# Layer norm scaling and casts on GpSimd, the position convolution on TensorE

## What was changed

The scaling of both layer norms (48 tiles each) goes from VectorE to GpSimd and is done in two halves of three tiles, each as soon as its statistics are there; the second layer norm's first half has a place twelve steps ahead of the second. The casts of the remainders of q and k to bf16 go from VectorE to GpSimd. The position convolution, three operations over 746 columns on ScalarE and VectorE, becomes for each quarter of the columns three products of TensorE with diagonal matrices of the taps, summed in PSUM, and one copy with bias by ScalarE. The residual with its bias is one operation of GpSimd instead of six. The jobs stand at new places, the last jobs of a batch (o_cols, out) stand in the main part of the batch after it, and the tables of unused products are new.

```diff
...
-HB_AT, STATS1_AT, AGGR1_AT, XN_AT = 0, 2, 4, 6
+HB_AT, STATS1_AT, AGGR1_AT = 0, 2, 4
 S_AT = tuple(10 + 4 * t for t in range(6))
 EXP_AT = tuple(12 + 4 * t for t in range(6))
 P_AT = tuple(13 + 4 * t for t in range(6))
 A_AT = tuple(16 + 4 * t for t in range(6))
 LN2_AT = tuple(18 + 4 * t for t in range(6))
-YN_AT, CONV_AT, QK_AT = 40, 42, 44
-PLACES = {(1, "F"): "h_rows0", (1, "G"): "h_rows1", (7, "F"): "xn_cols0", (7, "G"): "xn_cols1",
-          (8, "F"): "q0", (9, "F"): "k0", (9, "G"): "k1", (11, "F"): "q1",
-          (41, "F"): "y_cols0", (42, "F"): "y_cols1", (44, "F"): "qh0", (45, "F"): "qh1", (45, "G"): "kh0",
-          (46, "F"): "kh1", (46, "G"): "v0", (47, "F"): "v1"}
+RESID_AT, QK_AT = 42, 44
+PLACES = {(1, "F"): "h_rows0", (1, "G"): "h_rows1", (6, "F"): "xn_cols0", (7, "F"): "xn_cols1",
+          (7, "G"): "q0", (8, "F"): "k0", (8, "G"): "k1", (9, "F"): "q1",
+          (34, "F"): "y_cols0", (36, "G"): "conv0", (38, "F"): "conv1", (40, "F"): "qh0", (40, "G"): "y_cols1",
+          (42, "F"): "conv2", (43, "F"): "kh0", (44, "F"): "conv3", (45, "F"): "qh1", (46, "F"): "kh1", (46, "G"): "v0"}
...
-END = {(27, "F"): "o_rows0", (31, "F"): "o_rows1", (43, "F"): "o_rows2", (55, "F"): "o_rows3",
-       (59, "F"): "o_cols0", (63, "F"): "o_cols1", (67, "F"): "out0", (71, "F"): "out1"}
-LAST_END = {(27, "F"): "o_rows0", (31, "F"): "o_rows1", (43, "F"): "o_rows2", (52, "F"): "o_rows3",
-            (54, "F"): "o_cols0", (54, "G"): "o_cols1", (56, "F"): "out0", (56, "G"): "out1"}
+END = {(27, "F"): "o_rows0", (31, "F"): "o_rows1", (43, "F"): "o_rows2", (55, "F"): "o_rows3"}
+AFTER = {(33, "F"): "o_cols0", (37, "G"): "o_cols1", (44, "F"): "out0", (44, "G"): "out1"}
+LAST_END = {(52, "F"): "o_rows3", (54, "F"): "o_cols0", (54, "G"): "o_cols1", (56, "F"): "out0", (56, "G"): "out1"}
...
-WARM_MID = {4: 1, 26: 2, 28: 2, 30: 2, 32: 2, 42: 2, 44: 4, 46: 2}
-WARM_ROWS = {0: 3, 4: 6, 8: 1, 32: 4, 36: 3, 40: 4, 44: 3}
-WARM_END = {4: 1, 8: 1, 12: 1, 16: 1, 20: 1, 24: 1, 32: 2, 34: 1, 40: 1, 42: 1, 44: 3, 46: 1}
-ALONE_MID = {4: 2, 6: 2, 8: 2, 10: 2, 12: 2, 14: 2, 16: 2, 18: 2, 20: 1, 22: 2, 24: 1, 26: 2, 28: 2, 30: 2, 32: 2, 34: 2, 36: 2, 38: 2, 40: 2, 42: 2, 44: 2}
+WARM_MID = {4: 1, 12: 2, 16: 2, 20: 2, 24: 2, 28: 2, 42: 2}
+WARM_ROWS = {0: 3, 4: 5, 8: 1, 32: 3, 36: 3, 40: 4, 44: 3}
+WARM_END = {4: 1, 8: 1, 12: 1, 16: 1, 20: 1, 24: 1, 42: 1}
...
+    QUARTERS = ((0, H2 // 2 + 1), (H2 // 2 + 1, H2 // 2), (H2, H2 // 2 + 1), (H2 + H2 // 2 + 1, H2 // 2))
...
+            for k, weight in enumerate((posw[:, 0:1], posw1[:], posw[:, 2:3])):
+                nc.gpsimd.tensor_scalar(taps[:, k, :], ident[:], weight, None, ALU.mult).then_inc(s_taps, 1)
...
             def front_ops(p, fb):
-                for ln, at in ((0, AGGR1_AT), (1, LN2_AT[-1])):
+                for ln, at, tiles in ((0, AGGR1_AT, range(3)), (0, AGGR1_AT, range(3, NT)),
+                                      (1, LN2_AT[2], range(3)), (1, LN2_AT[5], range(3, NT))):
                     if p == at:
 
-                        pool.wait_ge(s_lmv, NT * (2 * fb + ln + 1))
-                        apart(nc.gpsimd.tensor_scalar(ln_ve[:], ln_mv[:, :, 1], EPS, None, ALU.add)).then_inc(s_lve, 1)
-                        pool.wait_ge(s_lve, 2 * fb + ln + 1)
-                        nc.gpsimd.tensor_tensor(ln_pow[:], ln_ve[:], neg_half[:], ALU.pow).then_inc(s_lpow, 1)
-                        pool.wait_ge(s_lpow, 2 * fb + ln + 1)
-                        nc.gpsimd.tensor_tensor(ln_rstd[:], ln_pow[:], real[:], ALU.mult).then_inc(s_lrs, 1)
+                        done = 4 * fb + 2 * ln + tiles[0] // 3 + 1
+                        some = slice(tiles[0], tiles[-1] + 1)
+                        pool.wait_ge(s_lmv, NT * (2 * fb + ln) + tiles[-1] + 1)
+                        apart(nc.gpsimd.tensor_scalar(ln_ve[:, some], ln_mv[:, some, 1], EPS, None, ALU.add)
+                              ).then_inc(s_lve, 1)
+                        pool.wait_ge(s_lve, done)
+                        nc.gpsimd.tensor_tensor(ln_pow[:, some], ln_ve[:, some], neg_half[:, some], ALU.pow
+                                                ).then_inc(s_lpow, 1)
+                        pool.wait_ge(s_lpow, done)
+                        nc.gpsimd.tensor_tensor(ln_rstd[:, some], ln_pow[:, some], real[:, some], ALU.mult
+                                                ).then_inc(s_lrs, 1)
+                        pool.wait_ge(s_lrs, done)
+                        for t in tiles:
+                            nc.gpsimd.tensor_scalar((xn, yn)[ln][:, t, :], (h1, h2)[ln][:, t, :], ln_mv[:, t, 0:1],
+                                                    ln_rstd[:, t:t + 1], ALU.subtract, ALU.mult
+                                                    ).then_inc((s_xn, s_yn)[ln], 1)
...
-                if p == CONV_AT:
+                if p == RESID_AT:
 
                     pool.wait_ge(s_h2, NT * fb + NT)
-                    for t in range(NT):
-                        nc.gpsimd.tensor_tensor(hT[:, fb, P * t:P * (t + 1)], h2[:, t, :], wob_row[:], ALU.add
-                                                ).then_inc(s_resid, 1)
+                    nc.gpsimd.tensor_tensor(hT[:, fb, :].rearrange("p (t c) -> p t c", t=NT), h2[:],
+                                            wob_row[:].unsqueeze(1).broadcast_to([P, NT, P]), ALU.add
+                                            ).then_inc(s_resid, 1)
...
-            def last_parts(fb):
-                for w in range(2):
-
-                    pool.wait_ge(s_rem, 2 * fb + w + 1)
-                    pool.wait_ge(s_p2, 2 * fb + w + 1)
-                    parts_free(pool, w, 2, fb)
-                    nc.gpsimd.tensor_tensor(parts[:, w, 2, 0:N], rem[:, w, :], parts[:, w, 1, 0:N], ALU.subtract
-                                            ).then_inc(s_p3, 1)
+            def last_parts(w, fb):
+                pool.wait_ge(s_rem, 2 * fb + w + 1)
+                parts_free(pool, w, 1, fb)
+                nc.gpsimd.tensor_copy(parts[:, w, 1, 0:N], rem[:, w, :]).then_inc(s_p2, 1)
+                pool.wait_ge(s_p2, 2 * fb + w + 1)
+                parts_free(pool, w, 2, fb)
+                nc.gpsimd.tensor_tensor(parts[:, w, 2, 0:N], rem[:, w, :], parts[:, w, 1, 0:N], ALU.subtract
+                                        ).then_inc(s_p3, 1)
...
+                if front is not None and place(j) == QK_AT + 2:
+                    last_parts(0, front)
...
-                if b >= 0 and j == (58 if b == B - 1 else 72):
-
-                    copied(pool, "out1", b)
-                    pool.wait_ge(s_out, 32 * b + 16)
-                    for f in range(2):
-                        nc.gpsimd.tensor_tensor(res[:, 3 * f:3 * f + 3, :].rearrange("p t c -> p (t c)"),
-                                                proj[:, 3 * f:3 * f + 3, :].rearrange("p t c -> p (t c)"),
-                                                hT[:, b, 3 * P * f:3 * P * (f + 1)], ALU.add).then_inc(s_res, 1)
+                if b > 0 and j == 46:
+                    result(b - 1)
+                if b == B - 1 and j == 58:
+                    result(b)
...
+                elif kind == "conv":
+                    first, count = QUARTERS[half]
+                    for k in range(3):
+                        last = mm(bank[:, 0:count], taps[:, k, :], yT[:, first + k:first + k + count], k == 0, k == 2)
...
+                elif kind == "conv":
+                    first, count = QUARTERS[half]
+                    ins = nc.scalar.activation(y2T[:, first:first + count], bank[:, 0:count], ACT.Identity,
+                                               bias=vec[:, 5:6])
...
-                if p == CONV_AT:
-
-                    copied(act, "y_cols1", fb)
-                    nc.scalar.activation(y2a[:], yT[:, 1:N + 1], ACT.Identity, bias=vec[:, 5:6],
-                                         scale=posw1[:]).then_inc(s_y2a, 1)
...
-            def normalised(ln, tiles, fb):
-                if 0 in tiles:
-
-                    dve.wait_ge(s_lmv, NT * (2 * fb + ln + 1))
-                    dve.wait_ge(s_lrs, 2 * fb + ln + 1)
-                for t in tiles:
-                    nc.vector.tensor_scalar((xn, yn)[ln][:, t, :], (h1, h2)[ln][:, t, :], ln_mv[:, t, 0:1],
-                                            ln_rstd[:, t:t + 1], ALU.subtract, ALU.mult).then_inc((s_xn, s_yn)[ln], 1)
-
-            def part2(w, fb):
-                dve.wait_ge(s_rem, 2 * fb + w + 1)
-                parts_free(dve, w, 1, fb)
-                nc.vector.tensor_copy(parts[:, w, 1, 0:N], rem[:, w, :]).then_inc(s_p2, 1)
...
-                if p == XN_AT:
-                    normalised(0, range(NT), fb)
...
-                if p == YN_AT:
-                    normalised(1, range(0, 3), fb)
...
-                if p == YN_AT:
-                    normalised(1, range(3, NT), fb)
-                if p == CONV_AT:
-                    dve.wait_ge(s_y2a, fb + 1)
```

(90 more changed lines are left out.)

## The computation

```python
def _L0_tok_ref(x, W, b, gamma, beta):          # 5 frames side by side, then a batch norm over (batch, frame)
    xc = jnp.concatenate([x[:, i:i + T_out, :] for i in range(5)], axis=-1)
    h = jax.nn.relu(jnp.einsum('btf,of->bto', xc, W) + b)
    mean = jnp.mean(h, axis=(0, 1)); var = jnp.mean(jnp.square(h - mean), axis=(0, 1))
    return gamma * (h - mean) * jax.lax.rsqrt(var + EPS) + beta

def _L0_attn_ref(x, Wq, bq, Wk, bk):
    q = (x @ Wq + bq) * 128 ** -0.5
    k = x @ Wk + bk
    attn = jax.nn.softmax(jnp.einsum('bqe,bke->bqk', q, k), axis=-1)
    return jnp.einsum('bqk,bke->bqe', attn, x)

def _L0_ffn_ref(x, pos_w, pos_b, qkv_w, qkv_b, wo_w, wo_b):      # 8 heads of 16 channels, the 16 best keys a query
    pos = lax.conv_general_dilated(x.transpose(0, 2, 1), pos_w, window_strides=(1,), padding=[(1, 1)],
                                   feature_group_count=c, dimension_numbers=('NCH', 'OIH', 'NCH'))
    x = x + (pos + pos_b[None, :, None]).transpose(0, 2, 1)
    q, k, v = (_split_heads(t, h) for t in jnp.split(x @ qkv_w.T + qkv_b, [c, 2 * c], axis=-1))
    _, idx = lax.top_k(jnp.einsum('bmd,bpd->bmp', q * c ** -0.5, k), 16)
    attn = jax.nn.softmax(jnp.einsum('bmd,bmkd->bmk', q * scale, k[idx]), axis=-1)
    out = jnp.einsum('bmk,bmkd->bmd', attn, v[idx])              # heads side by side again
    return out @ wo_w.T + wo_b

h = _L0_tok_ref(x, ...)
h = h + _L0_attn_ref(_layernorm(h), ...)
h = h + _L0_ffn_ref(_layernorm(h), ...)
```

## Where the time went without the edit

| what | value |
|---|---|
| time, median of 3 runs | 1348.47 us (1347.75 to 1348.65) |
| profiled execution: its own time, its span | 1346.88 us, 1344.8 us |
| VectorE (DVE) busy | 1162.6 us, 86% of the span, 1982 instructions |
| TensorE (PE) busy, with the unused products | 1132.7 us, 84% |
| ScalarE (ACT) busy | 977.5 us, 73% |
| GpSimd (POOL) busy | 250.7 us, 19% |
| the three main operations of VectorE, 384 each | 357.4, 354.8 and 356.1 us |
| the unused products and the products with wo_cols, fp32 128 x 128 | 984, 292 ns each |
| ScalarE's y2a, the first step of the position convolution | 8 of 1012 ns |
| first and last scaling xn of the first layer norm start at | 85.5 and 1038.3 us |

### One profiled run, no edit

The page is one execution under the profiler, slowest core; times in us unless marked ns, Lnnn a source line. Parts: engine busy times, 40 slices in busy tenths (PEclk is TensorE's granted clock), DMA queues, the critical chain, the costliest instruction groups (busy, mean ns, idle before and its releaser), DMA issues. The chain is left out here.

```text
span 1344.8 us, 34922 instructions
## 1 busy us (share of the span) xinstructions
PE 1132.7 (84%) x13233; PEld 841.1 (63%) x13233; DVE 1162.6 (86%) x1982; ACT 977.5 (73%) x1653; POOL 250.7 (19%) x619
## 2 busy tenths in 40 slices
PE   6965698889888889889888898889888988888885
PEld 4634466566666666566666666566666666666664
DVE  0123599999999999999999999999999999999994
ACT  2134488778877788778877888778877887767764
POOL 0002301221123111321023111321122102311101
PEclk9978799999999999999999999999999999989998
DMA  2100100010011001010011000100001001100100
GB/s 72 45 0 1 53 20 19 14 51 20 20 31 51 14 19 31 31 39 14 18 31 54 19 15 27 42 31 20 17 25 54 20 20 30 46 20 19 31 19 12
DMA packets 36763, 37.52 MB, mean 28 GB/s; under 512 B 5048, under 2 KB 36472, under 8 KB 36600
## 3 DMA queue, kind: packets, MB, share of 16 engines
q1 hardware_dynamic: 36600, 35.31, 8.5%
HBM read 22.80 MB, written 12.49 MB: 26 GB/s over the span
## 5 line engine op out<-in xcount | busy, mean ns | idle before, releaser
L577 PE MATMUL pair<-stack 98*128 98x128 bf16 (+1 forms) x3072 | 475.8, 248 | 107.3 <-ACT wT L881 54.0
L577 PEld LDWEIGHTS pair<-stack 98*128 98x128 bf16 (+1 forms) x3072 | 273.1, 98 | 294.8 <-issue 138.7
L890 ACT ACTIVATE pen<-pair,top_b 128x746 bf16<-128x746 f32 x384 | 339.7, 885 | 142.8 <-DVE top_b L1068 139.3
L1055 DVE MAX8 top_a<-pair 128x8 f32<-128x746 f32 x384 | 357.4, 931 | 24.0 <-PE pair L577 23.6
L881 ACT ACTIVATE wT<-pair 128x768 f32<-128x768 f32 x384 | 310.8, 809 | 82.7 <-PE pair L577 82.4
L1068 DVE MAX8 top_b<-rest 128x8 f32<-128x746 f32 x384 | 356.1, 927 | 7.9 <-issue 0.4
L1061 DVE MATCH_REPLACE8 rest<-top_a,pair 128x746 f32<-128x746 f32 x384 | 354.8, 924 | 0.9 <-issue 0.9
L577 PE MATMUL pair<-neg_big,pen 128*128 128x128 bf16 x2304 | 312.1, 221 | 0.0
L577 PEld LDWEIGHTS pair<-neg_big,pen 128*128 128x128 bf16 x2304 | 226.8, 98 | 4.2
L548 POOL CAST shift<-top_a 128x2 bf16<-128x2 f32 x192 | 37.2, 194 | 797.4 <-DVE top_a L1055 617.8
L577 PE MATMUL pair<-W_cols,wo_cols 128*128 128x128 f32 x984 | 163.3, 292 | 1.0
(11 more groups left out here) (115 smaller groups left out, 1110.9 us busy)
## 6 DMA issues: line engine op xcount, KB each, us to landing
qk_parts<-parts SPq DMA_DIRECT2D x48, 192.0 KB, 1.9
stack<-qk_parts SPq DMA_DIRECT2D x128, 72.0 KB
stack<-qk_parts SPq DMA_DIRECT2D x128, 48.0 KB
stack<-qk_parts SPq DMA_DIRECT2D x128, 24.0 KB
x_sb<-in_x_dram SPq DMA_DIRECT2D x8, 375.0 KB
out_dram<-res SPq DMA_DIRECT2D x8, 320.0 KB
out_dram<-res SPq DMA_DIRECT2D x8, 53.0 KB
W_rows<-in_L_tok_W_dram SPq DMA_DIRECT2D x1, 320.0 KB, 3.1
```

Of the source, the lines that this page charges most:

```text
L577: return nc.tensor.matmul(o, lhsT=l, rhs=r, start=start, stop=stop, skip_group_check=True)
L890: nc.scalar.activation(halves(pen[:, s, 0:N]), pair[s][:, :, 0:H2], ACT.Relu, bias=top_b[:, s, 7:8], scale=-1.0).then_inc(s_pen, 1)
L1055: apart(nc.vector.max(top_a[:, s, :], pair[s][:, :, 0:H2])).then_inc(s_ta, 1)
```

## A guess before measuring

VectorE was taken to bound the part where the change acts. From 1348.5 us, 45 us of its operations and 5 us of waits went off and 6 us came back: 1304 us, range 1291 to 1326 us.

## Measured

The kernel now needs 2.7% less time.

The changed kernel takes 1311.82 us (median of 4 runs, 1310.0 to 1312.12) against 1348.56 us on the same chip: a ratio of 0.973, with a 95% interval of 0.9719 to 0.9742. That is 36.7 us, or 2.7%, less. The spans of the two profiled executions are 1344.8 and 1310.0 us.

What follows compares the result with a forecast made beforehand.

Steps and rivals of the forecast that it cites:

- what leaves its queue shortens the main parts one for one: Main parts: time taken from VectorE's queue shortens them equally, unless another engine comes up to its pace; 45 us.
- Main parts, 44 us forecast: Main parts: 45 us of VectorE's operations and 5 us of waits gained, 6 us taken back for TensorE or GpSimd's shift.
- counted as a gain of VectorE's time like the rest: Five groups leaving VectorE: about 51 us, 6.4 us for each batch, seven of eight fronts beside a main part.
- 454 ns, an addition's time, for the upper bound: GpSimd: 96 added scalings at most 454 ns each; with 16 casts, up to 8.6 us for each batch.
- the strongest way to the slower side: GpSimd's blocks ahead of the shift: 1.5 us lost in six periods of each batch, 63 us more, about 1361 us.
- The spreading of the jobs: Last jobs of a batch at new places: the prediction gave no term for them.
- The first front, zero forecast: First front, alone: a little gained in the convolution, lost in the first layer norm, which runs its powers twice; zero.

## Review

### Why the prediction was right, and where it was short

The prediction was 1304 us (range 1291 to 1326, faster with 0.92). Measured were 1311.8 us against 1348.6 us, 36.7 us less.

**The main cause.** VectorE sets the pace beside the main parts: before and after it is busy for 135.8 and 135.0 of 140 us. Ten operations of each front left its queue for good: the second layer norm's scalings, the convolution and the casts. In the periods where they stood, 4.6 us went for each front, 30.5 us in all. With operations of the same sizes on VectorE, on data that nothing reads, and all real work left where the change puts it, the kernel took 1345.0 us, 33 us more. Two kinds of these operations ran slower than the originals, which is worth up to 8 us. So 25 to 33 of the 36.7 us are VectorE's time. The step "what leaves its queue shortens the main parts one for one" was right for these ten. The new tables of unused products were not changed by themselves in any run.

**Main parts, 44 us forecast, 40.9 us measured.** The sum was nearly right, but made of other terms. In the trace 30.5 us lie in the periods of these ten operations, 10.2 us in the four periods of the last jobs and 2.3 us in one that lost a job of TensorE, less 2.2 us in the period of the first layer norm's scalings. Two terms missed in opposite directions.

- The first layer norm's six scalings were counted as a gain of VectorE's time like the rest, and for seven batches, where only six have them beside a main part. In fact their period went from 7.55 to 7.99 us. GpSimd needs 797 ns for a scaling, where the prediction took 454 ns, an addition's time, for the upper bound. The six with their powers stand ahead of the shift, GpSimd's small operation on the largest values that TensorE waits for in every period. It began 1.84 us after its input was there. VectorE then waited for TensorE: 0.85 us for the first three scalings and 1.40 us for what follows the shift. With the second three behind the shift, and TensorE's jobs at the same later places in both kernels, this period fell from 7.50 to 5.62 us and the kernel from 1314.6 to 1305.2 us. The prediction had named this block as the strongest way to the slower side, for six periods of each batch. It came true in one.
- The spreading of the jobs was counted as nothing. Four periods in which VectorE lost no operation lost 1.7 us in each of six batches, because a last job of the batch before (0.83 us) no longer stands ahead of the scores. With these jobs back the kernel took 1327.3 us, about 16 us more. In its trace 10.3 us of it lie in these four periods, and 3.7 us in the period of the first layer norm's scalings, where TensorE's clock fell to 0.50 after a gap in two of six batches.

**The first front, zero forecast, 5.4 us longer.** It is the larger part of the shortfall, and the step that failed outright. The prediction let the convolution's gain pay for the first layer norm. With no main part beside it, this front puts each operation into the chain. The scalings of the first batch's first layer norm, timeline of the kernel before:

```profile
85.54 1.63 DVE L995 TENSOR_SCALAR xn<-h,ln_mv,ln_rstd 128x128 f32<-128x128 f32 x6 [2.28 <-POOL ln_rstd L500]
```

and after:

```profile
84.37 2.35 POOL L523 TENSOR_SCALAR xn<-h,ln_mv,ln_rstd 128x128 f32<-128x128 f32 x3
...
88.27 2.35 POOL L523 TENSOR_SCALAR xn<-h,ln_mv,ln_rstd 128x128 f32<-128x128 f32 x3
```

They ended at 87.2 us before and at 90.6 us after, 3.4 us later, though they began sooner. The second batch's six scalings stand in the same stretch, ahead of the first scores in TensorE's queue, and make up most of the rest. They ended at 149.6 us before and at 157.1 us after. TensorE's first scores waited for their load from DRAM in the kernel before:

```profile
153.83 0.80 PE L577 MATMUL pair<-stack 96*128 96x373 bf16 x2 [3.26 <-DMA stack<-qk_parts]
```

In the kernel after, they came only at 159.18 us, behind the transposes of the last three scalings and a job on them:

```profile
157.27 0.87 PE L655 MATMUL pair<-ident,xn 128*128 128x128 f32 x3 [3.04 <-POOL xn L523]
```

From the end of the first batch's statistics to the first main operation of VectorE it is 71.5 us before and 77.3 us after. With the scalings back on VectorE it is 72.1 us. With all of them on GpSimd, but the second three placed later and TensorE's jobs on them later too, it is 73.3 us, and the first scores wait for their load again. So a good part of the loss is the place of the block and of the jobs behind it, and not only GpSimd's price.

With these scalings back on VectorE and the jobs on them at their places of before, the kernel took 1303.9 us, 7 to 8 us less than with the whole change. As the change places it, the move of this one group cost more than it saved. With the scalings on GpSimd and the second three behind the shift the kernel took 1305.2 us, although its new places for TensorE's jobs made another period 1.3 us longer in each front. No run has that block without this fault, so whether GpSimd is the better engine for the group stays open.

The parts need not add up exactly: 25 to 33 us of VectorE's time and 10 to 16 us of spread jobs, less 7 to 8 us for the first layer norm's scaling, make 27 to 42 us, around the 36.7 us measured.

What GpSimd charges for a scaling agrees with the Trainium skill, GPSIMD Engine Reference, "Key points", by which VectorE is about twice as fast at elementwise work: here 797 against 341 ns. The cast does not show it on the mean, 806 against 842 ns, because VectorE's cast took 0.80 to 1.94 us in the kernel before where a subtraction of GpSimd ran beside it, and 0.53 to 0.55 us where none did.

### What to carry to other kernels

Count what an operation gives its old engine, and also which small operation stands behind its new place. On an engine that is 26% busy over the span, a block of 7.8 us (718.26 to 726.1 us of one batch of the changed kernel) still delayed the small operation behind it by 1.8 us, and with half of it behind that operation the period stood at its floor. Price a moved operation by a row of the same kind on the new engine, and the stage without overlap by itself: there the slower engine's time lies in the chain, and so does whatever it holds up in another engine's queue. When a change also moves jobs, look at the periods in which nothing else changed: here four of them held over a quarter of the gain.

### What the runs showed of the hardware

Some operations of VectorE took longer beside operations of GpSimd that read two tiles. In the kernel with operations of the moved sizes put back on VectorE, the first two lines stand beside such operations of GpSimd and the third beside none (timeline, VectorE):

```profile
708.41 1.54 DVE L1029 SCALAR_TENSOR_TENSOR idle_a<-hT,posw 128x746 f32<-128x746 f32 x1
...
721.71 1.77 DVE L1033 CAST idle_c<-hT 128x746 bf16<-128x746 f32 x1
...
725.10 0.52 DVE L1033 CAST idle_c<-hT 128x746 bf16<-128x746 f32 x1
```

GpSimd:

```profile
707.31 1.85 POOL L538 TENSOR_TENSOR hT<-h,wob_row 128x768 f32<-128x768 f32 x1
...
721.48 1.60 POOL L554 TENSOR_TENSOR parts<-rem,parts 128x746 bf16<-128x746 f32 x1
723.04 1.80 POOL L545 TENSOR_TENSOR rem<-qf,parts 128x746 f32<-128x746 f32 x1
```

The cast took 1.77 us inside GpSimd's two subtractions, and 0.52 us once the second had ended at 724.84. The product with addition took 1.54 us when it started inside an addition of GpSimd, and the next one 0.98 us after it. The search for the eight largest stayed at 0.92 to 0.94 us in all of these stretches. The Trainium skill, GPSIMD Engine Reference, "Specifications", states that the two engines share their SBUF interfaces and contend for instructions of VectorE in a two-port mode or with two SBUF inputs. The product with addition has two such inputs, and this trace agrees. It is not always VectorE that pays: in the kernel before, the two products of the convolution ran beside GpSimd's six additions of 128 x 128 and took 0.98 and 1.08 us, against 1.00 us each with nothing of GpSimd beside them, while the six additions took 3.94 us (704.17 to 708.11 us) against 2.53 us in the first front. That the cast runs in such a mode is not shown by a run of its own.
